# Attention scores from one 32-row group of the array per head, two heads alternating

### What is the reference?

```python
q, k, v = split_heads(q), split_heads(k), split_heads(v)   # 16 heads, d_k = 8
q, k = _apply_rope(q), _apply_rope(k)
scores = einsum('bhqd,bhkd->bhqk', q, k) / sqrt(d_k)
scores = where(causal, scores, -inf)
attn = _my_softmax(scores, axis=-1)
ctx = einsum('bhqk,bhkd->bhqd', attn, v)
```

### What does the change do?

The matmul of a head reads only the 32 rows of its head from `kbd` and `q`, instead of all 128; and the order goes block by block, two heads in turn, instead of head by head. Both matmuls still stream 256 columns and write the same places of `st`.

```diff
-                    for jj in range(2):
-                        h = 2 * c + jj
-                        g, j = h // HG, h % HG
-                        blocks = st[:, jj, :].rearrange("p (b c) -> p b c", b=2)
-                        mm(blocks[:, :, 0:P], kbd[:, p, g, j, 0:P], q[:, p, g, 0:S], start=True, stop=True)
-                        i = mm(blocks[:, :, P:S], kbd[:, p, g, j, P:S], q[:, p, g, P:QPAD], start=True, stop=True)
+                    for kb in range(TB):
+                        for jj in range(2):
+                            h = 2 * c + jj
+                            g, j = h // HG, h % HG
+                            rows = slice(j * HROWS, (j + 1) * HROWS)
+                            blocks = st[:, jj, :].rearrange("p (b c) -> p b c", b=2)
+                            i = mm(blocks[:, :, kb * P:(kb + 1) * P], kbd[rows, p, g, j, kb * P:(kb + 1) * P],
+                                   q[rows, p, g, kb * P:kb * P + S], start=True, stop=True)
                     i.then_inc(sem(f"st{c}"), 1)
```

### Where does the old version spend its time?

How to read it: one execution, slowest core, us unless ns; L and a number is a source line. 1 busy time by engine, 2 the same in 40 slices (tenths; PEclk the granted TensorE clock), 3 DMA queues, 4 the chain that set the end, 5 groups by cost and what they waited for, 6 DMA issues and landing times.

```text
span 711.9 us, 15935 instructions
## 1 busy us (share of the span) xinstructions
PE 576.5 (81%) x4295; PEld 451.8 (63%) x4327; DVE 474.3 (67%) x1308; ACT 345.1 (48%) x698; POOL 362.1 (51%) x496
## 2 busy tenths in 40 slices
PE   0571989889888988898889877879799999999930
PEld 0441667667666766676667554546699999999930
DVE  2161567777777677777777653476688888888835
ACT  2210646555456545654564444535366666666620
POOL 7330445676567556755675556335244443444436
PEclk9785999999999999999999997989999999999985
DMA  8126101110211011101110100076112111221128
GB/s 250 35 67 260 28 6 42 49 53 6 53 48 48 7 52 48 47 9 52 48 41 15 52 20 27 23 310 196 28 53 57 53 54 55 55 58 50 55 87 271
DMA packets 40172, 49.22 MB, mean 69 GB/s; under 512 B 6881, under 2 KB 34086, under 8 KB 39632
## 3 DMA queue, kind: packets, MB, share of 16 engines
q1 hardware_dynamic: 29808, 31.39, 15.1%
q0 software_dynamic: 4960, 13.82, 5.9%
q10 hardware_dynamic: 5376, 3.68, 1.7%
HBM read 26.96 MB, written 12.14 MB: 55 GB/s over the span
## 4 chain that ended last, share of the span: by engine, by line
PE 70%; DVE 14%; issue 7%; DMA 3%; ACT 2%; POOL 2%; SPq 1%; DVEq 0%; POOLq 0%; ACTq 0%
PE pv L1363 7%; PE pv L1124 6%; PE mx L1143 5%; PE st L1107 5%; PE big L1175 4%; PE st L1108 4%; PE big L1371 4%; PE mx L1140 3%; PE big L1257 2%; PE st L1349 2%; PE mx L1349 2%; DVE oh L854 2%; PE big L1154 2%; PE big L1088 2%; PE st L1351 2%
## 5 line engine op out<-in xcount | busy, mean ns | idle before, releaser
L756 DVE TENSOR_REDUCE nmax<-mx 128x2 f32<-128x512 f32 (+1 forms) x192 | 126.2, 684 | 65.7 <-PE mx L1144 28.8
L574 ACT ACTIVATE prob<-st 128x768 f32<-128x768 f32 x128 | 104.0, 812 | 82.7 <-PE st L1108 80.1
L534 POOL DMA_INDIRECT ydram<-yo,xr x75 | 73.7, 983 | 107.5 <-ACT yo L701 102.9
L441 POOL TENSOR_SCALAR_AFFINE_SELECT prob<-prob 128x512 f32<-128x512 f32 x128 | 81.5, 642 | 68.4 <-ACT prob L574 67.9
L1107 PE MATMUL st<-q,kbd 128*128 128x256 f32 x256 | 81.2, 339 | 4.2 <-ACT prob L574 3.4
L464 POOL DMA_INDIRECT routed<-pay,pos_i x64 | 65.4, 1022 | 26.9 <-issue 20.9
L1143 PE MATMUL mx<-kbd,q 128*128 128x512 f32 x128 | 67.4, 542 | 1.9 <-DVE nmax L756 1.8
L1108 PE MATMUL st<-q,kbd 128*128 128x256 f32 x256 | 68.1, 287 | 0.0
L690 ACT ACTIVATE gl<-fgl 128x384 f32<-128x384 f32 x75 | 39.4, 525 | 50.9 <-DVE fgl L1039 50.9
L1363 PE MATMUL pv<-we,actT 128*128 x450 | 62.4, 275 | 1.2 <-ACT actT L694 1.2
L1124 PE MATMUL pv<-prob,vaug 128*9 128x256 f32 (+1 forms) x1024 | 62.5, 369 | 0.6 <-ACT ctxT L581 0.6
(11 more groups left out here) (174 smaller groups left out, 1496.8 us busy)
## 6 DMA issues: line engine op xcount, KB each, us to landing
kbd<-kp SPq DMA_DIRECT2D x64, 128.0 KB
xr<-routed SPq DMA_DIRECT2D x77, 65.0 KB, 1.8
we<-in_we POOLq DMA_DIRECT2D x1, 4608.0 KB, 18.1
be_row<-in_be SPq DMA_DIRECT2D x1, 4608.0 KB, 19.9
be_row<-ydram SPq DMA_DIRECT2D x16, 256.0 KB, 7.1
we<-in_we SPq DMA_DIRECT2D x1, 2304.0 KB, 8.4
x2T_all<-x2T SPq DMA_DIRECT2D x16, 128.0 KB, 2.1
out<-be_row ACTq DMA_DIRECT2D x8, 256.0 KB, 4.0
```

The lines of the kernel that those rows point to most:

```text
L441: i = gp.affine_select(out=v, in_=v, compare_op=ALU.is_ge, fill=zero, base=0, pattern=[[0, 2], [0, 2], [1, P]], channel_multiplier=-1)
L534: gp.indirect_dma_start(out=ydram, out_offset=bass.IndirectOffsetOnAxis(ap=xr[:, k, D:D + 1].bitcast(U32), axis=0), in_=yo[:, k, :], in_of ...
L574: sc.activation(prob[:, c % 4], st[:, :, 0:PCOLS], ACT.Exp).then_inc(sem(f"exp{c}"), 1)
L756: ve.tensor_reduce(dst, src, AX.X, ALU.max, negate=True).then_inc(sem(f"nmax{k}"), 1)
```

### How fast was the old version?

| | |
|---|---|
| time, median of 3 runs | 712.73 us (711.49 to 713.4) |
| profiled execution, first to last instruction | 711.9 us |
| mean granted TensorE clock | 0.914 |
| TensorE matmul busy | 576.5 us, 81% |
| TensorE weight load busy | 451.8 us, 63% |
| VectorE / GpSimd / ScalarE busy | 474.3 / 362.1 / 345.1 us |
| 100 to 400 us: TensorE busy | 268.69 us, clock 0.93 |

### Did it help?

Run time went up by 0.61%.

The changed kernel takes 716.68 us (median of 20 runs, 712.71 to 722.12), the kernel before 712.18 us (20 runs, 710.44 to 715.96). The ratio is 1.0061, with a 95% interval of 1.004 to 1.0082: slower by 4.5 us. The profiled execution took 713.19 us and spans 711.4 us. It is one of the fastest of the 20, and the spans of the two profiles differ by 0.5 us the other way (711.4 after, 711.9 before), so a profile alone does not show what costs most of the other runs more.

The account below looks back on a forecast made before the run. The prediction took TensorE to bound the attention steps: 1.65 us a step saved by overlap against 1.85 us for shape changes, about 3 us lost in all, plus 2 us for poor overlap, gave 717 us, range 699 to 736.

Parts of the forecast that it names:

- The balance it was built on: Score chunks in attention steps: 1.65 us a step saved by overlapping heads, 1.85 us paid for changes of array shape.
- Pairs of heads overlap: Score chunks 0 to 6: each head pair runs side by side, saving two slots, 0.23 us a chunk, 1.65 us a step.
- The extra 2 us: Score chunks: 2 us added to the time for part of the loss if head pairs overlap poorly.
- The price of a change of shape: Around chunks 0 to 6: 0.12 us going in, 0.19 coming out; twelve changes at about 0.155 make 1.85 us a step.
- TensorE alone sets the pace: Attention steps of about 23 us: before the logits the chain runs on TensorE alone; its waits stand at a step's end.
- chunk 7 lies in the wait for the one-hot sums: End of a step: chunk 7 fills TensorE's wait for the one-hot sums; only chunks 0 to 6 stand on the chain.
- the forecast's net of 0.2 us a step: Attention steps: 1.85 us added less 1.65 us saved, 0.2 us a step lost, about 3 us over 16 steps.
- The way to the other side: Score chunks: row groups change shape at some 0.05 us, pairs overlap fully; 1.05 us a step gained, about 699 us; faster: 0.31.

### Why was the prediction right, and where its sum was off?

The forecast was 717 us, slower by a few microseconds, and 716.68 us came. The balance it was built on holds, the overlap of two heads against changes of the array's shape. Two steps were off, in opposite directions, and that the forecast lies so close is in part luck. In what follows a step works on one sequence, of sixteen, and its scores come in eight chunks (0 to 7) of two heads, four matmuls each.

Pairs of heads overlap and save two slots of 0.117 us per chunk: it holds fully. A chunk took four slots; now two matmuls begin together and the chunk holds two slots. When both heads were put into one row group of 64 rows, so that the array still changed shape but nothing could overlap, a chunk took 0.67 us instead of 0.43 and the kernel 725.7 us instead of 716.7. The extra 2 us that the forecast set aside for imperfect overlap had no cause.

The price of a change of shape was put at 0.155 us, the mean of 0.12 in and 0.19 out, read from the context matmuls: this is the step that failed, and by size. It measured 0.20 us going in and 0.19 to 0.20 coming out, 0.15 where transposes follow. Six ways in at 0.20, four ways out at 0.19 to 0.20 and two at 0.15 make 2.27 us a step in place of 1.85, against 1.65 us saved. TensorE thus loses 0.6 us a step, 10 us in all, where the sum had 0.2 us and 3 us. The Trainium skill, "TensorEngine Tiling (Array Packing)", section Tiling Modes, says that tiles load weights and multiply independently and that a change of the tiling mode drains the engine; the paired starts and the 0.20 us agree with both.

That TensorE alone sets the pace from the start of a step to the router's logits: this held in the kernel before as it stood, with 3.4 us at half clock in each step, and not in the same kernel at full clock. With TensorE's waits at the end of a step filled by useless matmuls, the half clock between the steady steps went away, and in the unchanged kernel the layer norm's chain over VectorE, GpSimd and ScalarE then decided when TensorE could go on. With the change, the shape changes of chunks 0 and 1 took the place of that wait (0.27 us: two ways in at 0.20, ways out at 0.15 and 0.19, less four slots of 0.117); another 0.1 to 0.2 us went into a wait for the exponential ahead of chunk 2, and chunk 7 lies in the wait for the one-hot sums of the router, as forecast. The logits began 16.7 us into the step with the change and 16.5 without it, and the whole step at full clock took 22.89 against 22.78 us. So of the 0.6 us that TensorE loses 0.11 us was left there, and the forecast's net of 0.2 us a step came near because two errors worked against each other.

The main cause of the outcome is that the change trades overlap for shape changes at nearly even value: 1.65 us a step gained, 2.27 us paid. TensorE loses some 10 us in all, of which 4.5 us came out in the time; at full clock waits took up 0.5 of the 0.6 us a step. Not in the sum was the granted clock. In 20 runs the changed kernel has a mean clock of 0.908, in 24 runs the kernel before, taken beside the experiments, 0.917. Among runs with a clock of 0.912 to 0.916 (nine of each kernel) the means are 714.7 and 711.5 us, so about 3 us remain at equal clock and the rest goes with the clock. These go together in the runs; that the change causes the lower clock was not shown. With the waits filled, the kernel before took 700.3 us and the changed one 704.9 us, against 712.1 us for the kernel before without filling. Changing the first two of the sixteen steps alone gave 701.6 us and the twelve steady steps alone 699.4 us, where the kernel before without filling took 710.7 us. So the start seems to cost more (some 2.7 us against 0.5), but these intervals overlap, and how the 4.5 us divide between the start and the steady steps stays open.

The way to the other side that the forecast named, cheap shape changes at 0.05 us, did not happen: every way in measured 0.20 us.

### What carries over to other kernels?

Two slots saved (0.235 us) do not cover a way in and a way out of 0.15 to 0.2 us each, so pack more work between two shape changes or leave the shape alone. By these prices row groups would pay where more matmuls of the same shape follow each other; no run here tried it. Read the price of a shape change at both of its ends, as the extra time of the first matmul inside and of the first one behind. And look at the granted clock step by step before putting a small difference down to instructions: here filling TensorE's waits with useless work was worth 12 us, more than the change under study.

### What did the runs show of the hardware that was not expected?

Useless matmuls in TensorE's waits made the kernel before faster, 700.3 us instead of 712.1 (ratio 0.9815, 0.9759 to 0.9872; 0.983 by the two medians alone). Without them TensorE falls to half clock behind the two waits, of up to 1.6 and 1.4 us, at the end of each steady step; with them it stays at full clock there. These windows of the kernel before show the half clock between two stretches at full clock (columns: the bounds, length, busy time of TensorE's matmuls, its weight loads, VectorE, ScalarE and GpSimd with the number of instructions, then the granted clock, the DMA share and GB/s):

```profile
...
205.00:207.40 2.40, 1.38 (x25) 0.86 (x25) 2.20 (x13) 0.37 (x1) 1.49 (x4) 0.99 0.73 211
207.40:210.80 3.40, 3.40 (x25) 1.70 (x24) 2.03 (x6) 0.37 (x1) 0.31 (x2) 0.50 0.06 20
210.80:214.00 3.20, 3.20 (x25) 2.69 (x24) 2.31 (x5) 2.16 (x4) 1.41 (x3) 1.00 0.00 0
...
```

The order in which two heads' matmuls are issued made no difference that the runs can tell: head by head they began in pairs too, and the time was 714.5 us, against 716.7 with the heads in turn (ratios to the kernel before 1.0006 to 1.007 and 1.004 to 1.0082).

A small VectorE operation can be held by GpSimd. The one-hot comparison has two inputs in SBUF and 48 elements; its durations (min/median/max in ns, then first and last start and the shape) were, in the kernel before and in a changed kernel whose score matmuls read 64 rows, so that the two heads could not overlap:

```profile
...
L854 DVE TENSOR_TENSOR oh<-iota_e,top_f x16: 209/1236/1289, 110.1 to 457.2; 128x48 f32<-128x48 f32 x16
...
```

```profile
...
L854 DVE TENSOR_TENSOR oh<-iota_e,top_f x16: 207/208/209, 115.8 to 468.7; 128x48 f32<-128x48 f32 x16
...
```

The kernel before runs two of GpSimd's masks meanwhile, as its timelines show (226.5 to 229 us, GpSimd and then VectorE; start us, us, engine, line, operation):

```profile
...
227.28 1.24 POOL L441 TENSOR_SCALAR_AFFINE_SELECT prob<-prob 128x512 f32<-128x512 f32 x2
...
```

```profile
...
227.35 1.24 DVE L854 TENSOR_TENSOR oh<-iota_e,top_f 128x48 f32<-128x48 f32 x1
...
```

The comparison ends just behind the second mask, here by 0.07 us. In the kernel before, the twelve comparisons that begin within 0.08 us after a mask's start take 1.24 to 1.29 us, and the four that begin while no mask runs take 0.21. In the kernel with 64 rows all sixteen begin while no mask runs and take 0.21 us, even where a mask starts right behind, as in its timeline from 256.5 us on:

```profile
...
256.53 0.21 DVE L854 TENSOR_TENSOR oh<-iota_e,top_f 128x48 f32<-128x48 f32 x1
256.57 0.67 POOL L441 TENSOR_SCALAR_AFFINE_SELECT prob<-prob 128x512 f32<-128x512 f32 x1 [0.53 <-ACT prob L574]
```

The Trainium skill, "GPSIMD Engine Reference", section Specifications, says that GpSimd shares its SBUF interfaces with VectorE and that VectorE instructions with two SBUF inputs contend with it; the 1.24 against 0.21 us agree. The comparison lies on the chain of waits in the kernel before and after the change alike, at 1.25 us a step. That it came clear of the masks is one reason why the kernel with 64 rows lost less (725.7 us) than its longer chunks say; that the slower TensorE moved the two apart is likely, but was not tested.
